# Where the search for the maxima, the statistics and the transposition of the maxima stand in each step of a fused attention kernel

## The diff under test

The units of the search are dealt out again over the slots (none in slots 8 and 9), and on TensorE they alternate with the rest of a slot's work, in parts. `transpose_m` goes from slot 9 to slot 8, with ScalarE's copy and the issue of the DMA moved to match; in step 0 the second half is transposed in slot 3 and no longer in slot 4. On VectorE `q_low` goes ahead of the moments and the reciprocals, `moments_a` goes up behind slot 2, `stats_a` goes to slot 8 of the step before (with the load of its rows one step earlier), and `quantise_weight` goes from step 1 to the prologue. The second projection of the queries is cut in two with a unit between.

```diff
@@ -67,9 +67,9 @@
 FIND_0 = [(t, 4 * half + 2 * q, 2) for half in range(2) for t in range(T) for q in range(2)]
 FIND = [(t, p, n) for t in range(T) for p, n in ((0, 3), (3, 3), (6, 2))]
 HALF = len(FIND_0) // 2
-WITH = (1, 2, 2, 2, 1, 0, 2, 1, 1, 0)
-WITH_0A = (2, 2, 2, 2, 0, 0, 0, 0, 0, 0)
-WITH_0B = (0, 0, 0, 0, 1, 3, 3, 3, 2, 0)
+WITH = (1, 1, 2, 2, 2, 1, 2, 1, 0, 0)
+WITH_0A = (3, 3, 2, 0, 0, 0, 0, 0, 0, 0)
+WITH_0B = (0, 0, 0, 2, 2, 2, 3, 3, 0, 0)
 
 
 def find(k):
@@ -436,8 +436,10 @@
 
             def step(k):
                 i, j, n, a, l = k - 2, k - 1, k + 1, k + 2, k + 3
-                if l < NB:
+                if k == 0:
                     load_x_a(l)
+                if l + 1 < NB:
+                    load_x_a(l + 1)
                 if j >= 0:
                     sums_and_last_outputs(j)
                 outputs(k, 0)
@@ -454,9 +456,9 @@
                     if a == 2:
                         sp.wait_ge(q_ones, 3)
                     stack_q(a)
-                outputs(k, 2)
                 if n < NB:
                     stack_m(n)
+                outputs(k, 2)
 
             for k in range(NB):
                 step(k)
@@ -720,11 +722,11 @@
                 if i >= 0:
                     quantise(i, 0)
                     quantise(i, 1)
+                if k == 0:
+                    max_half_transposed(1)
                 exps(k, 4)
                 if n < NB:
                     heads_out(k, 0)
-                if k == 0:
-                    max_half_transposed(1)
                 if a < NB:
                     q_high(a, 0)
                 if i >= 0:
@@ -747,10 +749,9 @@
                     layer_out(i)
                 exps(k, 8)
                 if n < NB:
+                    max_transposed(n)
                     heads_out(k, 2)
                 exps(k, 9)
-                if n < NB:
-                    max_transposed(n)
 
             for k in range(NB):
                 step(k)
@@ -931,6 +932,7 @@
             for t in range(T):
                 stats_a(2, t)
             moments_a(2)
+            quantise_weight()
             q_low(1, 0)
             maxima(0, 0)
             maxima(0, 1)
@@ -941,8 +943,8 @@
             def step(k):
                 i, j, n, a, l = k - 2, k - 1, k + 1, k + 2, k + 3
 
-                def hunt(z):
-                    for of, u in hunted(k, z):
+                def hunt(z, part=0, parts=1):
+                    for of, u in hunted(k, z, part, parts):
                         maxima(of, u)
 
                 if i >= 0:
@@ -952,29 +954,25 @@
                 hunt(0)
                 if i >= 0:
                     moments_c(i)
-                if k == 1:
-                    quantise_weight()
                 hunt(1)
                 hunt(2)
+                if k == 0:
+                    for t in range(T):
+                        stats_a(l, t)
                 if l < NB:
-                    stats_a(l, 0)
-                    stats_a(l, 1)
+                    moments_a(l)
                 hunt(3)
-                hunt(4)
-                if l < NB:
-                    stats_a(l, 2)
-                    stats_a(l, 3)
+                hunt(4, 0, 2)
+                if n == NB:
+                    heads_out(k, 0)
                 if a < NB:
                     q_low(a, 0)
-                if l < NB:
-                    moments_a(l)
-                if n == NB:
-                    heads_out(k, 0)
-                if j >= 0:
-                    reciprocals(j)
+                hunt(4, 1, 2)
                 if a < NB:
                     q_low(a, 1)
                 hunt(5)
+                if j >= 0:
+                    reciprocals(j)
                 if n == NB:
                     heads_out(k, 1)
                     quantised_transposed(i)
@@ -982,7 +980,9 @@
                 if n == NB:
                     layer_out(i)
                 hunt(7)
-                hunt(8)
+                if l + 1 < NB:
+                    for t in range(T):
+                        stats_a(l + 1, t)
                 if j >= 0:
                     normalise(j)
                 if n == NB:
@@ -1058,15 +1058,16 @@
                                                    xn[:, t, c * P:c * P + P], ident[:, :])
                     last.then_inc(xt_done, 1)
 
-            def project_q(k, c):
-                if c == 0:
+            def project_q(k, c, parts=(0, 1)):
+                if c == 0 and 0 in parts:
                     pe.wait_ge(xt_out, C * (k + 1))
                 if c == 0 and k == 0:
                     pe.wait_ge(pro_act, 6)
-                for i in range(C):
+                for i in parts:
                     last = nc.tensor.matmul(ps[:, GP + c], w_t[:, 0, i, c * P:c * P + P], xn_t[:, i],
                                             start=i == 0, stop=i == C - 1)
-                last.then_inc(q_done, 1)
+                if C - 1 in parts:
+                    last.then_inc(q_done, 1)
 
             def values_main(s):
                 if s == 0:
@@ -1253,10 +1254,12 @@
                             row_scores(of, u)
 
                     scores(k, 0)
+                    hunt(0, 0, 2)
                     if j >= 0:
                         values(j, 3)
+                    hunt(0, 1, 2)
+                    if j >= 0:
                         left_values(j, 3)
-                    hunt(0)
 
                     scores(k, 1)
                     hunt(1, 0, 2)
@@ -1270,26 +1273,30 @@
                     hunt(2, 1, 2)
 
                     scores(k, 3)
+                    if k == 0:
+                        transpose_m_half(1)
+                    hunt(3, 0, 2)
                     left_values(k, 0)
-                    hunt(3, 0, 2)
+                    hunt(3, 1, 2)
                     if a < NB:
                         project_q(a, 0)
-                    hunt(3, 1, 2)
 
                     scores(k, 4)
-                    if k == 0:
-                        transpose_m_half(1)
+                    hunt(4, 0, 2)
                     if a < NB:
-                        project_q(a, 1)
-                    hunt(4)
+                        project_q(a, 1, (0,))
+                    hunt(4, 1, 2)
+                    if a < NB:
+                        project_q(a, 1, (1,))
 
                     scores(k, 5)
                     hunt(5, 0, 2)
                     values(k, 1)
+                    hunt(5, 1, 2)
                     left_values(k, 1)
-                    hunt(5, 1, 2)
 
                     scores(k, 6)
+                    hunt(6, 0, 2)
                     if i >= 0:
                         if a < NB:
                             transpose_xq(i, qlo_out, C * (a + 1))
@@ -1297,26 +1304,25 @@
                             transpose_xq(i, x1_ready, C * (i + 1))
                     if k == 1:
                         transpose_layer_weight()
-                    hunt(6)
+                    hunt(6, 1, 2)
 
                     scores(k, 7)
                     hunt(7, 0, 2)
                     if i >= 0:
                         layer(i)
+                    hunt(7, 1, 2)
                     values(k, 2)
-                    hunt(7, 1, 2)
 
                     scores(k, 8)
+                    if n < NB:
+                        transpose_m(n)
                     if k == 1:
                         spread_reciprocals(j, wf_out, 1)
                     elif k > 1:
                         spread_reciprocals(j, ff_out, C * (i + 1))
-                    hunt(8)
                     left_values(k, 2)
 
                     scores(k, 9)
-                    if n < NB:
-                        transpose_m(n)
                     if j >= 0:
                         output(j, 0)
                         output(j, 1)
```

## The program it belongs to

```python
def attn(Q, K, V, mask):                      # Q: (4, 1024, 256), K = V = ctx: (4, 154, 256)
    q, k, v = split(Q @ Wq.T), split(K @ Wk.T), split(V @ Wv.T)    # 16 heads of 16
    scores = jnp.einsum('bhsd,bhtd->bhst', q, k) / math.sqrt(D_K)
    scores = jnp.where(mask, scores, -1e9)
    out = jnp.einsum('bhst,bhtd->bhsd', jax.nn.softmax(scores, axis=-1), v)
    return out.transpose(0, 2, 1, 3).reshape(b, s, d) @ Wo.T + bo

def ffn(x, weight, bias):
    return quantize_e4m3(x).astype(f16) @ quantize_e4m3(weight).astype(f16).T + bias

x = x + attn(_layernorm(x), ctx, ctx, mask)
x = x + ffn(_layernorm(x), L0_ffn_weight, L0_ffn_bias)
```

## Where the time went without the edit

| what | value |
| --- | --- |
| median of 3 runs | 344.68 us (341.11 to 346.15) |
| the profiled execution, its own time | 343.38 us |
| its span in the trace | 341.6 us |
| mean granted TensorE clock | 0.882 of full speed |
| TensorE matmul (PE) busy | 265.8 us, 78% |
| VectorE (DVE) busy | 194.7 us, 57% |
| ScalarE (ACT) busy | 156.3 us, 46% |
| GpSimd (POOL) busy | 111.9 us, 33% |

### One profiled run, no edit

The page is one execution under the profiler, slowest core; times in us unless marked ns, Lnnn a source line. Parts: engine busy times, 40 slices in busy tenths (PEclk is TensorE's granted clock), DMA queues, the critical chain, the costliest instruction groups (busy, mean ns, idle before and its releaser), DMA issues. The chain is left out here.

```text
span 341.6 us, 4945 instructions
## 1 busy us (share of the span) xinstructions
PE 265.8 (78%) x1736; PEld 120.3 (35%) x1736; DVE 194.7 (57%) x475; ACT 156.3 (46%) x228; POOL 111.9 (33%) x129
## 2 busy tenths in 40 slices
PE   5956749665659698979888987989897889694943
PEld 5732423211213143225323432344343234142832
DVE  2880735684376557746874586457637745163153
ACT  1630143423325335753675367455854664744103
POOL 6768100160000404351525072407032421635410
PEclk9996987988869679969998999699989699999895
DMA  7752585065200452267127602921490202321101
GB/s 224 237 182 77 168 112 93 18 143 106 82 4 15 123 79 80 79 139 147 56 79 151 166 27 92 172 70 34 153 169 26 79 23 81 93 77 57 69 0 61
DMA packets 26589, 32.82 MB, mean 96 GB/s; under 512 B 6875, under 2 KB 21187, under 8 KB 26563
## 3 DMA queue, kind: packets, MB, share of 16 engines
q1 hardware_dynamic: 22480, 22.80, 28.6%
q0 software_dynamic: 2160, 7.87, 7.3%
q10 hardware_dynamic: 1923, 1.81, 1.8%
HBM read 18.55 MB, written 9.57 MB: 82 GB/s over the span
## 5 line engine op out<-in xcount | busy, mean ns | idle before, releaser
L808 DVE TENSOR_REDUCE m_neg<-ps 128x3 f32<-128x462 f32 (+1 forms) x200 | 103.4, 563 | 81.4 <-PE ps L1135 80.5
L641 ACT ACTIVATE p_t<-ps 128x1024 f32<-128x1024 f32 x64 | 65.5, 1023 | 70.7 <-PE ps L1162 70.7
L1135 PE MATMUL ps<-k_all,q_st 49*128 49x154 f16 x512 | 37.8, 247 | 25.9 <-DVE m_neg L808 25.0
L1135 PEld LDWEIGHTS ps<-k_all,q_st 49*128 49x128 f16 x512 | 17.5, 98 | 82.9 <-DVE m_neg L808 53.2
L1191 PE MATMUL ps<-p_t,v_all 128*32 128x512 f32 x256 | 42.9, 749 | 0.0
L1196 PE MATMUL ps<-pl_t,v_all 128*128 128x512 f32 x64 | 39.4, 699 | 0.0
L487 POOL TENSOR_TENSOR rs_a<-ve_a,half 128x4 f32<-128x4 f32 x8 | 8.2, 1031 | 94.1 <-DVE ve_a L785 93.9
L1067 PE MATMUL ps<-xn_t,w_t 128*128 128x512 f32 x64 | 32.7, 640 | 5.9 <-issue 5.9
L1162 PE MATMUL ps<-q_st,k_all 50*128 50x512 f16 x128 | 26.9, 416 | 9.9 <-DMA q_st<-m_t 7.8
L521 POOL TENSOR_TENSOR rs_c<-ve_c,half 128x4 f32<-128x4 f32 x8 | 8.2, 1029 | 78.4 <-DVE ve_c L851 78.4
L1215 PE MATMUL ps<-w_t,a_t 128*128 128x256 f32 x128 | 29.7, 385 | 2.4 <-DVE a_t L828 2.4
(11 more groups left out here) (112 smaller groups left out, 313.6 us busy)
## 6 DMA issues: line engine op xcount, KB each, us to landing
q_st<-q_dram SPq DMA_DIRECT2D x42, 128.0 KB, 4.7
x_a<-in_x_dram SPq DMA_DIRECT2D x8, 512.0 KB, 4.3
x_c<-in_x_dram POOLq DMA_DIRECT2D x8, 512.0 KB, 3.9
a_raw<-o_t SPq DMA_DIRECT2D x32, 128.0 KB, 2.7
out_dram<-y POOLq DMA_DIRECT2D x7, 512.0 KB, 3.8
q_dram<-q_hi SPq DMA_DIRECT2D x7, 256.0 KB, 2.2
q_dram<-q_lo SPq DMA_DIRECT2D x7, 256.0 KB, 2.7
k_all<-k_dram SPq DMA_DIRECT2D x6, 120.0 KB, 4.5
```

Source lines behind the costliest of these rows:

```text
L641: nc.scalar.activation(dst, ps[:, SC:SC + 2], ACT.Exp, scale=DK ** -0.5).then_inc(exp_done, 1)
L808: nc.vector.tensor_reduce(m_neg[:, t, at:at + n], ps[:, bank, 0:n * SK].rearrange("p (n k) -> p n k", n=n), X, ALU.max, negate=True).then_ ...
L1135: last = nc.tensor.matmul(dst, q_st[rows, k % QS, p0 + q, t * P:t * P + P], k_all[rows, p0 + q, k // 2, 0:SK], start=True, stop=not own)
```

## Forecast, written ahead of the run

TensorE was taken to bound the steps, below full speed. Savings of about 5 us (step 0), 9 (step 1), 3.5 each (steps 2 to 5) and 2.5 (step 6), 30 in all, gave 315 us, between 302 and 331.

## On the chip

The edit cost 1.3% of the run time.

The change gained nothing. Beside the kernel before it took a median of 346.24 us (344.86 to 347.00, four runs) against 342.89; the ratio is 1.0127, 95% interval 1.0071 to 1.0183. Measured again later it took 344.66 us (338.19 to 347.64, ten runs) against 342.85; ratio 1.0047, interval 0.9985 to 1.0109. A median here is over all runs of a kernel, while a ratio and its interval compare only the faster ones, those within 1.5% of the kernel's fastest. The profiled execution took 345.64 us, with a span of 342.7 us and a mean granted clock of 0.893 (before: 0.882).

What follows compares the result with a forecast made beforehand.

Steps and rivals of the forecast that it cites:

- Steps 2 to 5: Saving about 3.5 us each: 2.2 wait, 1.3 maxima, half of the clock's 3.1, less 1.5 charged.
- the output projection covers the chain of the maxima but for 0.4 us: At step borders after that of steps 0 and 1 (3.41 us), the projection hides the chain except 0.4 us.
- the wait for q_lo: TensorE empty 2.2 us in step 4; q_lo ahead of moments and reciprocals removes 7.4 us in four steps.
- The slow clock: Step 4's 8.1 us at clock 0.58 behind the q_lo wait lose about 3.1 us; half counted as saved.
- Spreading the units: Attacks 25.0 us of TensorE waits for maxima; 1.3 us a step counted as saved in steps 2 to 5.
- a new squeeze: Slots 6 and 7: reciprocals (about 1.05 us) between two units, less ScalarE slack; charged 1 to 1.5 us a step.
- Step 0: First step: about 5 us saved, from its border with the next step and steadier units.
- Step 1: Step that held the weight's quantisation, at a mean clock of 0.77: about 9 us saved.
- Step 6: The step before the last: about 2.5 us saved.
- The prologue: VectorE idled over 8 us before the first q_lo of step 1, so quantising the weight should fit there.
- The way to the other side that I named: Slots 6 and 7 wait some 3 us every step, holding the clock down; prologue 5 us later: about 352 us; slower 0.03.

## Review

### Why the prediction was wrong

I forecast 315 us, 30 less than before; it came out at 346 us and, measured again, at 345, not faster. Steps 2 to 5 were to give 14 of the 30 us and gave none: they took 4.3 us more in one trace and as long as before in a second. Of VectorE's and TensorE's work part was right; the DMA side was not looked at.

- **The step that failed: that at the steps' border the output projection covers the chain of the maxima but for 0.4 us, so that the rows of maxima cost nothing there after the change either.** That was true of the old order of transfers alone. The change puts VectorE's reciprocals behind q_lo, and SyncE issues the store of q behind the store of the reciprocals, so in step 3 that store slipped from 18.8 to 22.3 us into the step. The stacking of the queries (six transfers that read the stored q back) slipped with it, and filled the DMA engines just when the small rows of maxima have to pass. The wait for these rows at the ends of steps 2 to 5 rose from some 0.4 us each to 9.5 us in all in one trace and 6.6 in a second, about as much as the 7.4 us that the wait for q_lo gave back. **This is the main cause: with the store of q put ahead of the reciprocals' store and nothing else altered, the kernel took 333.0 us (331.2 to 335.2) in place of 346.2 and 344.7 (338.2 to 347.6), and the ratio to the kernel before went from 1.013 and 1.005 to 0.969.** In the two traces of the change alone steps 2 to 5 took 133.8 and 129.4 us, in the two with that store ahead 125.9 and 126.8. It is not the whole shortfall: even so these steps gained 3.6 and 2.7 us, not 14.
- **The slow clock did not go, it moved.** I counted on half of 3.1 us a step, 6 in four. TensorE's matmuls in steps 2 to 5 took 114.3 us before, 113.3 in one trace of the change and 108.9 in the other, as with the store of q first (108.7). In the first trace, behind a border wait of 2.75 us, the clock fell and a block of eight matmuls took 1.94 us instead of 1.06. In the other it fell to 0.50 of full speed, the lower of its two levels, behind the wait of 2.02 us at the start of step 6, and that step took 31.0 us at a mean clock of 0.72 and not 25.3 at 1.00. So the term can be worth 5.4 us in these steps, but the clock took it back there or later. The length of a wait alone doesn't decide it: step 4, behind 2.63 us, ran at 1.00.
- **Spreading the units: the sign was wrong in steps 2 to 5.** I took 1.3 us a step off the waits for maxima, which were 1.6 a step, and charged up to 1.5 for a new squeeze. The waits rose from 6.3 to 11.0 us in the four steps. The squeeze in slot 6 that I named, the reciprocals between two units, makes 1.2 us of a step where 0.7 stood before. Another wait I had not seen: VectorE's moments now run beside GpSimd's residual, and in two of the steps TensorE waited some 1.3 us for it (the rows are in the last section). The waits of early slots, which the spreading was to remove, stayed at 0.9 us a step.
- **Step 0: forecast 5 us saved, measured 5.5 and 3.1 lost in two traces.** TensorE's wait at its end fell from 3.4 us to 1.3 and 2.1. But SyncE issues the second half's rows behind the first output, for which it waited until 72.0 us while the rows were copied by 66.2; slot 5 stood 3.2 us (2.0 in the second trace). With these two issues swapped the step took 38.5 us, what it took before the change: the new table with three units in a slot gains nothing there.
- **Step 1 was right**: 9 us forecast, 8.9 and 8.6 measured; with the quantisation put back in it the step took 36.2 us, so some 3.5 of the 9 are that move. **Step 6 was right in most traces**: 2.5 us forecast, 4.3 measured in one of the change's traces and 2.9 to 4.3 in all five of its variants, but in the change's other trace the slow clock fell there and the step took 1.5 us more than before.
- **The prologue: I said that the quantisation fits into VectorE's idle time there.** On VectorE it does. But GpSimd's normalisation beside it took 3.50 us in place of 2.16, and the load of x_c that follows it went from 34.4 to 36.8 us, next to the store of q at 37.0. Where that load was first, step 0 started at 52 us, where the store was first, at 47 to 49. It can cost about 4 us, not in every execution. With the quantisation put back in step 1 the start was 49.8 us and step 1 3.7 us longer, so this part is not settled by a run of its own.
- **The way to the other side that I named**, 352 us, came nearer to the time, for another reason: waits in slots 6 and 7 that hold the clock down, and a prologue delayed on VectorE. The waits in slot 6 came, with 0.5 us a step more than before; the larger ones, with the clock behind them, came at the steps' borders, from DMA.

With three orders on SyncE changed (the store of q first, the second half's rows ahead of the first output, and the first half's rows ahead of the stacking in the prologue), the kernel took 331.6 us beside 342.9 before: the change then gains 3.8%, and even that lies just outside the 302 to 331 us that I gave. The three orders without the change were not tried, so how much of the 3.8% needs it is not shown. Nor was it shown that 315 us can be had; the waits for maxima and the tail stay.

### What to carry to other kernels

When work moves on an engine, follow each semaphore that it releases into the queue of the engine that issues DMAs: a transfer behind it in program order moves too, and so does everything that those transfers collide with. A small transfer on the critical path needs the DMA engines free at its time, so read the DMA share of the microseconds around it, and not the time that it took before. Read more than one trace before a stage is called gained or lost: steps 2 to 5 of one and the same kernel took 133.8 us and 129.4, its step 6 25.3 us and 31.0.

### What the runs showed of the hardware

The same two rows of maxima (8 KB each) landed 1.3 us after their issue ended with the DMA engines nearly idle (a share of 0.07), and 5.0 us after it behind six stacking transfers of 128 KB and a store of 512 KB. The stacking kept the engines at a share above 1.1 at only 126 to 143 GB/s. Issued from another queue the rows still landed 5.7 us after their issue ended at one border, and in four steps they cost 5.65 us of waits, where the change's two traces have 9.53 and 6.63.

VectorE and GpSimd hold each other up. GpSimd's normalisation took 2.16 us before (first line), 3.50 beside the quantisation (second line), and 2.16 again with the quantisation put back in step 1:

```profile
26.28 2.16 POOL L499 TENSOR_SCALAR xn<-x_a,rs_a 128x256 f32<-128x256 f32 x4
```
```profile
27.34 3.50 POOL L501 TENSOR_SCALAR xn<-x_a,rs_a 128x256 f32<-128x256 f32 x4
```

And in step 4 of the changed kernel a VectorE instruction on four columns, 0.17 us in five of its eight executions, took 1.25 and ended with GpSimd's addition:

```profile
205.32 2.35 POOL L516 TENSOR_TENSOR x_bo<-x_c,bo_all 128x1024 f32<-128x1024 f32 x1
...
206.45 1.25 DVE L785 TENSOR_SCALAR ve_a<-mv_a 128x4 f32<-128x4 f32 x1
...
208.45 0.31 PE L1136 MATMUL ps<-k_all,q_st 49*128 49x154 f16 x4 [1.29 <-DVE m_neg L809]
```

The Trainium skill (SBUF — State Buffer, Who interferes with whom) says that the two engines share one pair of SBUF ports, and that when a VectorE instruction in a two-port mode meets one of GpSimd, the one that issues first holds the pair for its whole instruction. GpSimd's end at 205.32 + 2.35 = 207.67 us against VectorE's at 206.45 + 1.25 = 207.70 agrees with that; in which mode the instruction ran no trace here shows.
